# Attention inside a four-layer graph network: score ranges computed in the attention's own block, accumulator banks copied out by two engines, each batch normalised one slot later with a second residual buffer

## What was changed

1. `attention_ranges` no longer has a block of its own. Its instructions stand at the head of `attention_near`'s block. SP loads batch 0 and the mask, in one transfer, ahead of them. The row of batch 0 is made on the chip: DVE builds `g_select` (2048 columns), PE multiplies it with the exponentials in 16 matmuls, and ACT and DVE copy one half of the result each into `n_row`. The other batches' rows still come from memory. Engines wait for the semaphore `flagged` ahead of the branch.
2. The banks of `n_acc` are copied out undivided, at tile 0 of the next slot (`take`): banks 0, 2 and 4 by DVE, banks 1, 3 and 5 by ACT. PE's first matmul into a bank waits for that copy. DVE divides the copy in place at tile 2, as one reciprocal and four quarters; turns, projections and adds start one tile later.
3. The residual has two buffers. ACT normalises batch b in slot b+2, four blocks each at tiles 1, 2, 3 and 5; batch 6 thus falls into the ninth slot, where batch 7 keeps tiles 13 to 15. SP loads a residual ahead of the store of the one before. Four slots are unrolled at the head, and the loop of two slots runs once.

```diff
-        attention_ranges(prog, io, keep, weights, shared)
...
+def attention_ranges(prog, ctx, io, keep, shared, acc, row):
...
+    def sync(sp):
+        sp.dma_start(shared["mT"][:, :, :], io["mT"].rearrange("t p n -> p t n")).then_inc(shared["mT_in"], 16)
+        sp.dma_start(shared["wsb"][:, :], shared["weights"]).then_inc(shared["w_in"], 16)
+        sp.wait_ge(s["s2_copied"], 1)
+        sp.dma_start(io["s2row"], s2T[:, :]).then_inc(s["stored"], 16)
+        sp.wait_ge(s["e_copied"], 1)
...
+        act.wait_ge(s["row_spread"], 1)
+        act.activation(row[:, 0, 0:N // 2].rearrange("p (a n) -> p a n", n=512), acc[:, 2:4], ACT.Copy)\
+           .then_inc(s["row_ready"], 1)
...
+        pe.wait_ge(s["selected"], 1)
+        pe.wait_ge(s["e_copied"], 1)
+        for t in range(T):
+            last = pe.matmul(acc[:, 2 + t // 4, t % 4 * P:(t % 4 + 1) * P], select[:, t],
+                             erow[:, 1].rearrange("p b t -> p (b t)"), start=True, stop=True)
...
+        dve.tensor_copy(select[:, :, :], ident[:, 0:T].unsqueeze(2).to_broadcast([P, T, P])).then_inc(s["selected"], 1)
...
+        dve.wait_ge(s["row_spread"], 2)
+        dve.tensor_copy(row[:, 0, N // 2:N].rearrange("p (a n) -> p a n", n=512), acc[:, 4:6])\
+           .then_inc(s["row_ready"], 1)
...
-    TURN, PROJECT, ADD, COPY = ([k + 2 * q for q in range(QUARTERS)] for k in (1, 2, 4, 4))
-    DIVIDE, COLUMNS = 2, 8
-    NORMALISE = {13: (0, 6), 14: (6, 11), 15: (11, 16)}
+    TURN, PROJECT, ADD, COPY = ([k + 2 * q for q in range(QUARTERS)] for k in (2, 3, 5, 4))
+    TAKE, DIVIDE, COLUMNS = 0, 2, 8
+
+    NORMALISE = {1: (0, 4), 2: (4, 8), 3: (8, 12), 5: (12, 16)}
+    NORMALISE_LAST = {13: (0, 6), 14: (6, 11), 15: (11, 16)}
...
-        u = prog.sb(ctx, "n_u", [P, T, D])
+        u = prog.sb(ctx, "n_u", [P, NBANK, BANK * (D + 1)])
         ut = prog.sb(ctx, "n_ut", [P, QT, P])
-        xt = prog.sb(ctx, "n_xt", [P, T, D])
+        xt = prog.sb(ctx, "n_xt", [P, 2, T, D])
         hn = prog.sb(ctx, "n_hn", [P, T, D])
...
-            run_slots(eng, slot, B + 1, 2, 3)
+            run_slots(eng, slot, B + 1, 4, 3)
...
+            sp.dma_start(hb[:, 0, :, 0:D], batch_view(io["h1"])[0]).then_inc(h_in[0], 16)
+            ranges["sync"](sp)
+            sp.wait_ge(h_in[0], 16)
+            sp.wait_ge(g["flagged"], 1)
...
+                    if b.within(1, B + 1):
+                        if b.within(3, B + 1):
+                            sp.wait_ge(x_out, b.n * 16 - 32)
+                            sp.wait_ge(h_out, b.n * 16 - 32)
+                        sp.dma_start(xt[:, (b - 1).par], batch_view(io["x1"])[b.n - 1]).then_inc(x_in, 16)
                     if b.within(2, B + 1):
                         store(b - 2)
-                    if b.within(1, B + 1):
-                        if b.within(2, B + 1):
-                            sp.wait_ge(x_out, b.n * 16 - 16)
-                        sp.dma_start(xt[:, :, :], batch_view(io["x1"])[b.n - 1]).then_inc(x_in, 16)
                 batches(sp, slot)
                 store(Tile(B - 1))
...
+                def take(b):
+                    act.wait_ge(used, b.n * T + T)
+                    if b.within(1, B):
+                        act.wait_ge(u_turned, b.n * QUARTERS)
+                    for k in range(1, NBANK, 2):
+                        n = min(BANK, T - k * BANK) * (D + 1)
+                        act.activation(u[:, k, 0:n], acc[:, k, 0:n], ACT.Copy).then_inc(taken[1], 1)
...
+                        if b.within(1, B + 1) and j == TAKE:
+                            take(b - 1)
                         if b.within(1, B + 1) and j in COPY:
                             copy_turned(b - 1, COPY.index(j))
-                        if b.within(1, B + 1) and j in NORMALISE:
-                            normalise(b - 1, NORMALISE[j])
+                        if b.within(2, B + 1) and j in NORMALISE:
+                            normalise(b - 2, NORMALISE[j])
+                        if b.i is None and b.off == B and j in NORMALISE_LAST:
+                            normalise(b - 1, NORMALISE_LAST[j])
...
+                def take(b):
+                    dve.wait_ge(used, b.n * T + T)
+                    if b.within(1, B):
+                        dve.wait_ge(u_turned, b.n * QUARTERS)
+                    for k in range(0, NBANK, 2):
+                        n = min(BANK, T - k * BANK) * (D + 1)
+                        dve.tensor_copy(u[:, k, 0:n], acc[:, k, 0:n]).then_inc(taken[0], 1)
+
                 def divide(b):
 
-                    own = Chain(dve, rec_own, NBANK)
+                    own = Chain(dve, rec_own, 1)
                     own.step(b.n)
-                    dve.wait_ge(used, b.n * T + T)
-                    for k in range(NBANK):
-                        n = min(BANK, T - k * BANK)
-                        if k == 0 and b.within(1, B):
-                            dve.wait_ge(u_turned, b.n * QUARTERS)
-                        a3 = acc[:, k, 0:n * (D + 1)].rearrange("p (c j) -> p c j", j=D + 1)
-                        own.link(dve.reciprocal(rec[:, k * BANK:k * BANK + n], a3[:, :, D]))
-                        dve.tensor_tensor(u[:, k * BANK:k * BANK + n], a3[:, :, 0:D],
-                                          over(rec[:, k * BANK:k * BANK + n], D), ALU.mult).then_inc(normed, 1)
+                    for k in range(2):
+                        dve.wait_ge(taken[k], b.n * HALF_BANKS + HALF_BANKS)
+                    u4 = u[:, :, :].rearrange("p k (c j) -> p (k c) j", j=D + 1)
+                    own.link(dve.reciprocal(rec[:, 0:T], u4[:, 0:T, D]))
+                    for q in range(QUARTERS):
+                        at = slice(QT * q, QT * q + QT)
+                        dve.tensor_tensor(u4[:, at, 0:D], u4[:, at, 0:D], over(rec[:, at], D),
+                                          ALU.mult).then_inc(normed, 1)
 
                 def add(b, q):
                     if q == 0:
                         dve.wait_ge(x_in, b.n * 16 + 16)
...
-                            pe.wait_ge(normed, (b.n - 1) * NBANK + k + 1)
+                            pe.wait_ge(taken[k % 2], (b.n - 1) * HALF_BANKS + k // 2 + 1)
...
-                    if q == 0:
-                        pe.wait_ge(normed, (b.n + 1) * NBANK)
+                    pe.wait_ge(normed, b.n * QUARTERS + q + 1)
                     for c in range(QT):
-                        last = pe.transpose(pq[:, 0, c * P:(c + 1) * P], u[:, QT * q + c], ident[:, :])
+                        last = pe.transpose(pq[:, 0, c * P:(c + 1) * P], u_of(QT * q + c), ident[:, :])
                     last.then_inc(u_turned, 1)
```

More of the change, by code:

```diff
@@ new lines, in attention_ranges @@
+    ends = prog.sb(ctx, "g_ends", [P, 2, B])
+    ends_T = prog.sb(ctx, "g_ends_T", [2 * B, 1])
+    apart = prog.sb(ctx, "g_apart", [2 * B, 2 * B])
+    ones = prog.sb(ctx, "g_ones", [2 * B, P])
+    s2T = prog.sb(ctx, "g_s2T", [P, P])
+    dist = prog.sb(ctx, "g_dist", [P, 2, B, T])
+    erow = prog.sb(ctx, "g_erow", [P, 2, B, T])
+    wide = prog.sb(ctx, "g_wide", [P, 1])
+    ps = acc
+    select = prog.sb(ctx, "g_select", [P, T, P])
+    names = ("s2_turned", "s2_copied", "ends_own", "ends_turned", "ones_set", "spread", "known", "drawn",
+             "e_ready", "e_turned", "e_copied", "stored", "flagged",
+             "selected", "row_spread", "row_ready")
@@ new lines, in attention_ranges @@
+    s = {k: prog.sem(f"g_{k}") for k in names}
+    s1, s2 = keep["s1"], keep["s2"]
+    ident = keep["ident"]
+    def sync(sp):
[4 more added lines that the diff above has]
+        sp.wait_ge(s["e_copied"], 1)
+        sp.dma_start(io["erow"], erow[:, 1].rearrange("p b t -> p (b t)")).then_inc(s["stored"], 16)
+        sp.wait_ge(s["stored"], 32)
@@ new lines, in tensor @@
+    def tensor(pe):
+        pe.transpose(ps[:, 0, 0:P], s2[:, :, :].rearrange("p b t -> p (b t)"),
+                     ident[:, :]).then_inc(s["s2_turned"], 1)
+        pe.wait_ge(s["ends_own"], 3)
+        pe.transpose(ps[0:2 * B, 1, 0:P], ends[:, :, :].rearrange("p k b -> p (k b)"),
+                     ident[:, :]).then_inc(s["ends_turned"], 1)
+        pe.wait_ge(s["ones_set"], 1)
+        pe.wait_ge(s["ends_own"], 5)
+        pe.matmul(ps[:, 2, 0:2 * B], ones[:, :], apart[:, :], start=True, stop=True).then_inc(s["spread"], 1)
+        pe.wait_ge(s["e_ready"], 1)
+        pe.wait_ge(s["s2_copied"], 1)
+        pe.transpose(ps[:, 0, 0:P], erow[:, 0].rearrange("p b t -> p (b t)"),
+                     ident[:, :]).then_inc(s["e_turned"], 1)
+        pe.wait_ge(s["selected"], 1)
[3 more added lines that the diff above has]
+                             erow[:, 1].rearrange("p b t -> p (b t)"), start=True, stop=True)
+            if t == T // 2 - 1:
+                last.then_inc(s["row_spread"], 1)
+        last.then_inc(s["row_spread"], 1)
@@ L1239, in _ @@
         def _(act):
+            ranges["scalar"](act)
+            act.wait_ge(g["flagged"], 1)
```

(2 more changed lines are left out.)

160 lines of the change are left out of this document (65 added, 95 removed).

## The computation

```python
h = jnp.maximum(_layernorm(x, axis=-1), 0.0)
# attention of one layer, on h
Wh = jnp.einsum('bnf,fo->bno', h, W)
s1 = Wh @ a1
s2 = Wh @ a2
e = s1[:, :, None] + s2[:, None, :]
e = jnp.where(e >= 0, e, ALPHA * e)
e = jnp.where(adj_matrix[None] == 0, -jnp.inf, e)
attention = jax.nn.softmax(e, axis=-1)
h_prime = jnp.einsum('bij,bjo->bio', attention, Wh)
x = x + h_prime
h = jnp.maximum(_layernorm(x, axis=-1), 0.0)   # input of the next layer
```

## The kernel as it stood

| | |
|---|---|
| median of 3 runs | 3087.3 us (3080.78 to 3094.74) |
| profiled execution | 3078.25 us |
| its span | 3076.4 us |
| TensorE granted clock, mean | 0.958 |
| busy: PE / DVE / ACT / POOL | 2754.7 / 1648.3 / 1322.6 / 173.6 us |
| attention stage, first to last matmul of `n_acc` | 549.05 to 1091.6 us |

### One profiled run, no edit

The page is one execution under the profiler, slowest core; times in us unless marked ns, Lnnn a source line. Parts: engine busy times, 40 slices in busy tenths (PEclk is TensorE's granted clock), DMA queues, the critical chain, the costliest instruction groups (busy, mean ns, idle before and its releaser), DMA issues. The chain is left out here.

```text
span 3076.4 us, 38782 instructions
## 1 busy us (share of the span) xinstructions
PE 2754.7 (90%) x14533; PEld 2328.6 (76%) x14533; DVE 1648.3 (54%) x3207; ACT 1322.6 (43%) x2141; POOL 173.6 (6%) x97
## 2 busy tenths in 40 slices
PE   6799997899999959999999996998989867999987
PEld 6578886899999948888878775786767756778743
DVE  8766764666766733123331223878787863331246
ACT  2665554555556532112211112766766763221235
POOL 2000111000000100000000000001010000000000
PEclk9999997899999979999999998999999988999998
DMA  8545544222222143223321222111212125331258
GB/s 342 172 152 165 179 161 162 89 77 69 70 69 77 48 137 129 68 71 123 116 84 52 72 72 100 52 42 28 82 28 55 28 68 186 107 95 49 86 193 300
DMA packets 241189, 327.25 MB, mean 106 GB/s; under 512 B 13904, under 2 KB 155248, under 8 KB 236144
## 3 DMA queue, kind: packets, MB, share of 16 engines
q1 hardware_dynamic: 235248, 308.11, 31.1%
q10 hardware_dynamic: 5760, 16.78, 1.4%
...
## 5 line engine op out<-in xcount | busy, mean ns | idle before, releaser
L986 PE MATMUL l_acc<-l_a_hi,l_g_hi 128*128 128x512 f32 x1536 | 602.4, 392 | 40.6 <-DVE l_g_lo L917 31.6
L986 PE MATMUL l_acc<-l_a_lo,l_g_hi 128*128 128x512 f32 x1536 | 599.0, 390 | 0.0
L986 PE MATMUL l_acc<-l_a_hi,l_g_lo 128*128 128x512 f32 x1536 | 599.0, 390 | 0.0
L909 DVE TENSOR_TENSOR l_a_lo<-l_raw,l_a_hi 128x512 fp32r<-128x512 f32 x192 | 132.7, 691 | 762.1 <-ACT l_a_hi L859 762.1
L1346 PE MATMUL n_acc<-n_hb,n_p 128*128 128x129 f32 x4096 | 483.6, 280 | 46.7 <-DVE n_u L1304 30.9
L1346 PEld LDWEIGHTS n_acc<-n_hb,n_p 128*128 128x128 f32 x4096 | 477.4, 197 | 48.3 <-issue 27.8
L859 ACT ACTIVATE l_a_hi<-l_raw 128x512 fp32r<-128x512 f32 x192 | 121.1, 631 | 844.5 <-PE l_acc L986 817.5
L986 PEld LDWEIGHTS l_acc<-l_a_hi,l_g_hi 128*128 128x128 f32 x1536 | 289.5, 188 | 102.3 <-DVE l_g_lo L917 31.8
L1928 ACT ACTIVATE r_gate<-r_ps,r_bias 128x512 f32<-128x512 f32 (+2 forms) x504 | 297.6, 639 | 109.1 <-PE r_ps L2069 76.0
L1287 DVE SCALAR_TENSOR_TENSOR n_p<-n_e,n_cols,c_mT 128x2048 f32<-128x2048 f32 x128 | 295.9, 2345 | 80.4 <-ACT n_e L1257 59.3
L986 PEld LDWEIGHTS l_acc<-l_a_lo,l_g_hi 128*128 128x128 f32 x1536 | 289.6, 189 | 61.4 <-issue 1.4
...
## 6 DMA issues: line engine op xcount, KB each, us to landing
...
```

Of the source, the lines that this page charges most:

```text
L909: dve.tensor_tensor(a_lo[:, gp % RING], raw[:, gp % RING], a_hi[:, gp % RING].bitcast(F32), ALU.subtract).then_inc(a_low, 1)
L986: last = pe.matmul(acc[:, b], lhs[:, s, b * D:(b + 1) * D], rhs[:, gp % RING], start=(s == 0 and lhs is g_hi and rhs is a_hi), stop=(s == ...
```

## A guess before measuring

TensorE bound the attention stage, losing 7.1 us at each of six batch boundaries to a late division and lower clock. Boundaries -22.4 and +1.4, entry -4.2, tail +1.4 sum to -23.8; from 3087.3 this gave 3063.5 us, range 3048 to 3080.

## Measured

The kernel now needs 1.1% less time.

The changed kernel takes 3054.35 us (median of 4 runs, 3052.09 to 3057.60), the kernel before 3086.82 beside it (4 runs): a ratio of 0.9894 with a 95% interval of 0.9869 to 0.9919. The forecast was 3063.5. The profiled execution took 3053.07 us with a span of 3051.3, against a forecast of 3054.5 on the profile's scale.

A forecast was written before the change was run, and what follows sets the result against it.

The forecast's parts named there:

- full clock: At batch boundaries: TensorE keeps its full clock through waits of 0.75, 1.6 and 1.1 us.
- Rivals 1 to 3: At boundaries: clock still falls, 3078.5 us (chance 0.16); restart dearer, 3075 (0.14); half clock until tile 5, 3145 (0.04).
- rival 1: Clock still falls at each of the seven boundaries; time 3078.5 us, chance 0.16.
- The boundary: Between batches: waits of 3.4 us replace a cost of 7.1 at six boundaries, 22.4 saved; boundary 0 loses 1.4.
- The entry: From score ranges to first matmul: no own block, row made on chip; 4.2 us saved.
- the flag: In the entry: reading the flag and branching, after the row is there, takes 1.4 us before the columns.
- my row: In the entry: VectorE's copy of 128x2048, priced by the mask of the same width at 2.3 us.
- The tail: After the last batch: copies and batch 6's blocks stand before ScalarE's first turned copy, 1.4 us lost.
- The chain behind is the same: In the tail: after the first turned copy, 1.4 us late, the following work takes as long as before.
- The residual buffer at nothing: Second residual buffer saves nothing itself; without it the later normalisation would hold the load back.
- my case: Whole kernel: the forecast of 3063.5 us, with 3052 to 3073; chance 0.66.

The follow-up runs named there:

- e1: Changed kernel with the normalisation put back into the next slot, behind tiles 13 to 15, copies still at tile 0; 3063.54 us, ratio 0.9924 to the kernel before.
- e8: Changed kernel with one residual buffer, the load again behind the store; 3101.27 us, ratio 1.0052 to the kernel before.
- e6: e4 with 0 to 10 spare copies of bank 0 ahead of the real ones, lengthening TensorE's wait at the seven boundaries; 3065.25 us (one run).
- e3: Changed kernel with copies and late normalisation both undone, the entry and the unused second residual buffer kept; 3082.53 us, ratio 0.9989 to the kernel before.
- e9: e1 with the normalisation one tile later, eight blocks each behind tiles 14 and 15; 3049.91 us, ratio 0.9897 to the kernel before.
- e2: Changed kernel without the copies, dividing from the banks at tile 2 as before, late normalisation and both residual buffers kept; 3046.75 us, ratio 0.9868 to the kernel before.
- e4: Changed kernel with the copies moved from tile 0 to tile 2; 3041.14 us, ratio 0.9858 to the kernel before.
- e7: e4 with batch 6 normalised in the ninth slot at tiles 0 and 1, ahead of the turned copies; 3038.18 us, ratio 0.9848 to the kernel before.
- e10: e7 with the mask in two transfers, tiles 0 to 3 first; 3037.21 us, ratio 0.9852 to the kernel before.

## Afterwards

### Why the prediction held, and where its sizes were off

**The mechanism.** Short waits in place of the long one, at tiles 0, 1 and 3, each with the releaser that was forecast, and full clock through them: all as predicted. Rivals 1 to 3 are out by the clock of 1.00 and the sum of 2.4 us. For rival 1 a rule of the Trainium skill (TensorE: Matmul & The Clock Gate, "A second HAM failure mode: psum-queue depth-cycling") was weighed; with waits of 0.75, 1.01 and 0.62 between 3.8 and 7.4 us of matmuls the trace does not show such a swing. In e1 waits of 1.57, 0.75 and 1.01 us came within 15 us, and the clock stayed at 1.00. In e8 it fell behind 1.54 and 1.94 us with 1.13 us of work between them; whether the boundary's waits 14 us before have a part in it is not shown. So full clock was argued from the nearest rows and came true; e6 and e8 show where it would not have.

**The boundary was put too high**, 3.4 us of waits where there are 2.4. I summed ScalarE's three copies to 1.3 us; one by one they take 0.49, 0.49 and 0.29, but its raise starts 0.92 after the first of them (664.68 to 665.60), since each overlaps the next by 0.1. So the mask of tile 1 is 0.4 earlier, and TensorE is through tile 0 some 0.2 later: 1.01 of waiting, not 1.6. The same head start and a division of 2.5 us, at the low end, leave 0.62 before tile 3, not 1.1. Against this stand some 0.2 us at each of the two added waits, which I did not count: a group of matmuls ends 0.17 us after the next one can start (the turn at 612.71 takes 0.60, the matmuls behind it start at 613.14), and ahead of a wait that end is covered by nothing. So tile 0 takes 3.81 us for 3.6. Then a boundary costs 2.8: 6 x (7.1 - 2.8) = 25.8, less 1.0 at boundary 0, is 24.8; the batches gave 25.1. The forecast had 22.4 - 1.4 = 21.0. That is 4 of the 9 us between forecast and median.

**The entry** gave 5.3 instead of 4.2, by errors that partly cancel. From the start of the ranges the raise of tile 0 was over at 14.4 us (535.7 - 521.3), where I had 18.3 (542.3 - 524.0). The copy of `g_select` took 1.22 us and not 2.3; the sixteen matmuls 5.72 and not 7.2, at a mean granted clock of 0.65; the flag, put at 1.4 ahead of the columns, kept them waiting by nothing to speak of, since it had been known since 525. That is 1.1 + 1.5 + 1.3 of the 3.9. But the mask's transfer landed 16.7 us after its issue and took 2.8 back. I had it landed by 541, which was right (17 us after the start of the ranges; it was 17.1), and took that for early enough; after the errors above it was the bound. On the copy the Trainium skill (VectorE: DVE Perf Modes, "Why PSUM operands drop a tier") was right against my row, and the trace shows both halves of what it says: 2048 elements within SBUF in 1.22 us, 1024 out of PSUM in 1.23.

**The tail** was longer by 3.1, not 1.4. The first turned copy gives 0.9 of it (5.6 after the end for 4.7; the copies and the blocks overlap). The last normalisation then starts 25.7 us after the end where it started at 21.2, so 3.5 more are lost between the two, at the half clock; behind its start 1.3 are won. The 3.5 come from neither the copies nor the later normalisation: e3 has neither, its ninth slot works in the order of the kernel before, and its last normalisation starts at 25.3, its tail is 50.2 us. Windows behind the last batch, first of the kernel before, then of e9:

```profile
1091.67:1099.50 7.83, 3.20 (x16) 2.95 (x16) 4.04 (x13) 0.60 (x1) 0.00 (x0) 0.82 0.56 148
1099.50:1108.00 8.50, 4.74 (x34) 3.69 (x32) 5.92 (x22) 1.79 (x3) 0.00 (x0) 0.97 0.00 0
```

```profile
1064.64:1068.06 3.42, 2.90 (x12) 2.50 (x12) 1.61 (x5) 0.48 (x1) 0.00 (x0) 0.50 0.00 0
1068.06:1078.30 10.24, 4.35 (x32) 3.68 (x32) 6.44 (x36) 1.31 (x3) 1.08 (x1) 1.00 0.26 74
```

In these two the clock came back while TensorE turned and projected, and the tails are 46.3 and 43.5 us; in the profiled executions of the others it fell to 0.50 and stayed there, at 47.8 to 50.2 (e8, which waits for a load, apart). What decides that is open. e9 is a changed kernel too, so the change does not exclude it; with one profile a kernel, chance and cause can't be told apart. "The chain behind is the same" failed in this sense: its clock isn't.

**The residual buffer at nothing** was right, and its reason too: e8 shows the load held back by the later normalisation, 47 us in all by the medians.

**The median.** The two profiled executions differ by 25.2 us, the medians by 32.5. With the interval of the ratio the second is 25 to 40 us, so both agree; the kernel before had medians of 3083.0 to 3086.4 beside the experiments, where the forecast stood on 3087.3. Of the 9 us, the three stretches give 3.5 (4.1 from the batches and 1.1 from the entry, less 1.7 from the tail); the rest lies in the stages that the change leaves alone and is not resolved. The median stands at the lower end of my case: its own bounds add up to 3063.5 - 6.6 - 2.8 = 3054.1, not to the 3052 that I gave. So the mechanism was right, and that the total came within 0.3% is in part errors of opposite sign.

**Not forecast at all**: of the two moves, the late normalisation is what pays (e2), and the copies, which serve the boundary too (e1), cost more than they bring as placed: behind tile 0 they throw away the lead of three masked tiles (517.5 against 505.2 in e2). With both, copies at tile 2 take 0.2 us off each of e2's waits (e4). The shortest times are those of e7, e10 and e4, at 0.9848, 0.9852 and 0.9858, not to be told from one another; the intervals of e7 and e10 lie below that of the change.
